# Attention passes of a graph network: VectorE and TensorE without a hardware loop, block numbers read one by one

### Which function is being tuned?

```python
def attention(x, src, dst, W, att_src, att_dst):      # 4 heads of 64 channels
    h = (x @ W).reshape(N, H, C)
    a_src = (h * att_src).sum(-1)
    a_dst = (h * att_dst).sum(-1)
    alpha = leaky_relu(a_src[src] + a_dst[dst], 0.2)
    m = segment_max(alpha, dst)
    e = exp(alpha - m[dst])
    denom = segment_sum(e, dst)
    return segment_sum(h[src] * (e / denom[dst])[:, :, None], dst)
...
x = layernorm(x + attention(...) + bias)              # layer 0
x = layernorm(x + perceptron_with_edge_sums(x))       # layer 1
x = layernorm(x + attention(relu(attention(x))))      # layer 2, biases left out here
x = layernorm(x + relational_sum(x, weights, edge_type, edge_weight))
```

### What was edited?

VectorE's and TensorE's hardware loops in the attention passes are replaced by a Python loop, so all 59 batches are written out. On VectorE the 15 reads at the head of a batch are replaced by one read per step, placed behind the add of the step before. TensorE's reads stay as they are, 15 at a time. ScalarE and the DMA queue keep their loops. The check `if n:` leaves out the wait for the first kept matrix in the first batch only.

```diff
                 PRODUCTS = {2: node_scores, 4: turn_scores, 6: turn_tops}
                 maxima(0)
-                with pe.Fori(0, LOOPS) as i:
-                    for b in range(SLOTS):
-                        turn(i * SLOTS + b, i, b)
-                for b in range(PEELED):
-                    turn(LOOPS * SLOTS + b, LOOPS, b, last=b == PEELED - 1)
+                for q in range(BATCHES):
+                    turn(q, q // SLOTS, q % SLOTS, last=q == BATCHES - 1)
...
-                        if not isinstance(n, int):
+                        if n:
 
                             dve.wait_ge(t01_kept, n * 16)
...
-                def turn(q, i, b, last=False):
+                def block_of(s):
+
+                    _, vals = nc.values_load_multi_w_load_instructions(
+                        g.block_of[0:1, s:s + 1], engines=[ENG.DVE], min_val=0,
+                        max_val=BLOCKS - 1, skip_runtime_bounds_check_because=SKIP)
+                    return vals[0]
+
+                def turn(q, i, b, blk, last=False):
 
 
                     w = Own(own, q * NCH + PRE)
-                    blk = blocks_of(q, ENG.DVE)
                     n, j, m = after(i, b)
                     for k in range(filled(q)):
...
-                        add(q, k, blk[k], w)
+                        add(q, k, blk, w)
+                        if q * K + k + 1 < STEPS:
+                            blk = block_of(q * K + k + 1)
                         if not last:
                             maxima(2 * k + 1, n, j, m, w)
                     assert w.n == NCH or last, w.n
+                    return blk
...
-                with dve.Fori(0, LOOPS) as i:
-                    for b in range(SLOTS):
-                        turn(i * SLOTS + b, i, b)
-                for b in range(PEELED):
-                    turn(LOOPS * SLOTS + b, LOOPS, b, last=b == PEELED - 1)
+                blk = block_of(0)
+                for q in range(BATCHES):
+                    blk = turn(q, q // SLOTS, q % SLOTS, blk, last=q == BATCHES - 1)
```

### Where does the old version spend its time?

One profiled execution on the slowest core, in us unless ns is written; L12 is line 12 of the kernel. 1 busy time (PEld: TensorE's weight loads), 2 busy tenths in 40 slices (PEclk: granted clock), 3 DMA queues, 4 the chain that ended last, 5 costly groups with the idle time before them and its releaser, 6 DMA issues. The chain is left out here.

```text
span 7567.1 us, 108191 instructions
## 1 busy us (share of the span) xinstructions
PE 4676.3 (62%) x17068; PEld 3360.1 (44%) x17069; DVE 4400.4 (58%) x15255; ACT 3077.4 (41%) x11915; POOL 4211.6 (56%) x4426
## 2 busy tenths in 40 slices
PE   4566666604444457677777557777769997444443
PEld 2344444403333346344444334444438886333332
DVE  2577777774444447677777657777772111545546
ACT  1566666600000004577777447777763332000000
POOL 0566666517777740667777247677740002777774
PEclk9777777757677778677777667777779998676776
DMA  4545554423333321444444344444444444333333
GB/s 110 149 139 143 145 142 141 126 89 105 105 105 105 104 76 65 128 126 128 129 128 130 104 128 127 126 131 127 127 116 160 164 169 143 105 104 105 105 104 94
DMA packets 446604, 918.31 MB, mean 121 GB/s; under 512 B 83769, under 2 KB 270406, under 8 KB 446182
## 3 DMA queue, kind: packets, MB, share of 16 engines
q0 software_dynamic: 211632, 594.38, 28.6%
q1 hardware_dynamic: 234565, 320.40, 12.9%
HBM read 721.94 MB, written 168.54 MB: 118 GB/s over the span
## 5 line engine op out<-in xcount | busy, mean ns | idle before, releaser
L714 POOL DMA_INDIRECT sb_a_rows<-gat_rows,sb_src_rows x2637 | 2524.4, 957 | 1757.5 <-issue 1237.3
L818 ACT ACTIVATE sb_a_rows<-sb_a_rows,sb_a_ex 128x65 f32<-128x65 f32 x10548 | 2546.4, 335 | 5.7
L785 PE MATMUL ps_a_psum<-sb_a_rows,sb_a_onehot 128*128 128x268 f32 x5274 | 2071.3, 540 | 454.2 <-DVE sb_a_onehot L830 281.4
L1069 PE MATMUL ps_a_psum<-sb_a_rows,sb_a_onehot 128*128 128x256 f32 x3516 | 1076.8, 476 | 1304.4 <-DMA sb_a_rows<-node_rows,sb_src_rows 724.4
L785 PEld LDWEIGHTS ps_a_psum<-sb_a_rows,sb_a_onehot 128*128 128x128 f32 x5274 | 1247.5, 259 | 1027.3 <-DVE sb_a_onehot L830 618.8
L1069 PEld LDWEIGHTS ps_a_psum<-sb_a_rows,sb_a_onehot 128*128 128x128 f32 x3516 | 829.1, 245 | 1552.5 <-issue 1323.2
L1056 POOL DMA_INDIRECT sb_a_rows<-relation_rows,sb_rel_rows x879 | 836.2, 951 | 1034.6 <-ACTq L1046 766.9
L1100 DVE TENSOR_TENSOR sb_sums<-sb_sums,ps_a_psum 128x256 f32 x1758 | 736.3, 419 | 767.0 <-PE ps_a_psum L1069 747.1
L830 DVE TENSOR_SCALAR sb_a_onehot<-sb_iota_f,sb_place 128x128 f32<-128x128 f32 x2637 | 766.8, 291 | 690.7 <-issue 611.4
L849 DVE TENSOR_TENSOR sb_sums<-sb_sums,ps_a_psum 128x268 f32 x2460 | 1060.5, 431 | 64.4 <-PE ps_a_psum L785 27.6
L1056 POOL DMA_INDIRECT sb_a_rows<-node_rows,sb_src_rows x879 | 834.5, 949 | 455.5 <-issue 267.6
(11 more groups left out here) (193 smaller groups left out, 3413.8 us busy)
## 6 DMA issues: line engine op xcount, KB each, us to landing
relation_rows<-sb_rel_out SPq DMA_DIRECT2D x98, 1024.0 KB, 4.4
sb_a_turned<-edge_to_node SPq DMA_DIRECT2D x118, 480.0 KB
sb_a_rows<-gat_rows,sb_src_rows POOLq DMA_INDIRECT x2637
sb_a_places<-places_in_block SPq DMA_DIRECT2D x59, 480.0 KB
edge_to_node<-sb_a_turned SPq DMA_DIRECT2D x59, 480.0 KB
gat_rows<-sb_p_rows SPq DMA_DIRECT2D x21, 938.0 KB, 4.4
sb_f_own_rows<-gat_rows SPq DMA_DIRECT2D x21, 938.0 KB
sb_a_rows<-node_rows,sb_src_rows POOLq DMA_INDIRECT x879
```

Of the source, the lines that this page charges most:

```text
L714: pool.indirect_dma_start(out=G[:, q % SLOTS, k, :], out_offset=None, in_=g.table, in_offset=bass.IndirectOffsetOnAxis(ap=g.rows[:, q * K ...
L785: nc.tensor.matmul(p_sum[:, k % OHS, 0:ROW], onehot[:, k % OHS, :], G[:, b, k, :], start=True, stop=True).then_inc(summed, 1)
L818: last = act.activation(part, part, ACT.Copy, scale=ex[:, b, k * HEADS + h:k * HEADS + h + 1])
L1069: nc.tensor.matmul(p_sum[:, k % OHS, 0:DIM], onehot[:, k % OHS, :], G[:, b, k, :], start=True, stop=True).then_inc(summed, 1)
```

### How fast was the old version?

| what | value |
|---|---|
| time, median of 3 (lowest to highest) | 7558.13 us (7557.36 to 7563.72) |
| the profiled execution: time, span | 7568.9 us, 7567.1 us |
| busy: TensorE, VectorE, ScalarE, GpSimd | 62%, 58%, 41%, 56% of the span |
| gathers of the attention passes (L714) | 2637, 957 ns each |
| one-hots (L830) | 2637, 291 ns each |
| adds to the sums (L849) | 2460, 431 ns each |
| weighting on ScalarE (L818) | 10548, 335 ns each |
| sums on TensorE (L785) | 5274 records, 540 ns each |

### What was predicted before the run?

VectorE's head stalls were taken as what the others wait for, with GpSimd's gathers nearly the bound afterwards. The passes' 62 + 62 + 151 = 275 us, 235 of it taken, gave 7558 - 235 = 7323 us, 8 in 10 between 7225 and 7480.

### What happened to the run time?

The edit saved 4.2% of the run time.

| | before | after |
|---|---|---|
| time, median (lowest to highest) | 7557.74 us (7555.5 to 7563.72) | 7240.4 us (7238.72 to 7241.37) |
| ratio, with its 95% interval | | 0.9579 (0.9562 to 0.9595) |
| profiled execution: time, span | 7568.9 us, 7567.1 us | 7239.65 us, 7237.7 us |
| VectorE idle ahead of the one-hots | 611.4 + 77.8 us | 35.7 + 1.2 us |
| GpSimd waiting for sums, ahead of gathers | 332.5 us | 11.5 us |

The change makes the kernel 317.3 us faster. VectorE's busy time is the same (4400.4 and 4409.2 us) and so is GpSimd's; what went is idle time, and nearly all of it lies in the three attention passes. The next stage's gathers, for instance, take the same time in both: 1668.1 to 2769.3 us before, 1522.6 to 2621.2 us after.

The account below looks back on a forecast made before the run.

Parts of the forecast that it names:

- VectorE's stops of 3.30 us at an ordinary head and 6.27 us at a turn: Attention batch heads: VectorE, which the others wait for, idles 3.30 us, or 6.27 us where its loop turns back.
- The sum of 3.3 us for each batch, 584 us: Attention passes: VectorE's stalls at heads that go, 177 x 3.3 = 584 us.
- A turn gives back 3 to 4 us: Attention heads where VectorE's loop turns back: removing the turn and head reads saves about 3 to 4 us each.
- An ordinary head gives only about 0.8 us: Heads without a turn: about 0.8 us back, since VectorE next needs node products that TensorE's own 15 reads delay.
- the second and third pass, put at 62 us each: Two attention passes: 20 x (0.8 + 0.8 + 3.7) = 106 us from heads, less 44 us for reads, each.
- nearly the whole 3.3 us a batch comes back, 151 us: First attention pass: TensorE's products wait for VectorE's head work, so nearer 3.3 us a batch, 195 - 44 = 151 us.
- A read costs 0.22 us, and 0.05 us a step stays exposed: VectorE's steps: a read of 3.30 / 15 = 0.22 us mostly hides behind a 0.43 us add, 0.05 us allowed.
- about 7225 us is the floor: GpSimd's gathers: it waited 332.5 us for sums and hardly more can be won, so about 7225 us at best.
- 235 us come off: Whole kernel: 235 of the 275 us taken, since some batches meet GpSimd's limit, 7558 - 235 = 7323 us.
- The sum of 275 us: Three attention passes together: 62 + 62 + 151 = 275 us, close under GpSimd's limit.
- the cap: GpSimd's total wait for sums, 332.5 us, as the limit on what can be won.
- The other side: VectorE's steps: reads expose 0.35 us in each of 2637, 923 us against 584 us, 7897 us; slower given chance 0.12.

### Why was the prediction right in direction and range, and low in size?

**The main cause.** VectorE stood still at the heads of batches, in reads of block numbers and in turns of its loop. Its one-hot matrices and adds, and with them TensorE's sums, came late, and GpSimd may gather into a slot only when the sums have read it. The idle time ahead of its one-hots fell from 611.4 + 77.8 us to 35.7 + 1.2 us. GpSimd, which issues one gather each 1.25 us, then no longer waited: 332.5 us before, 11.5 us after, 321.0 us less, beside the 317.3 us that the kernel gained (7557.74 to 7240.4 us). That these two are so near is partly luck: between first and last gathers the passes gained 292 us in the profiles, and most of the rest came behind a pass's last gather, where GpSimd limits nothing. The attention passes now run at the pace of the gathers. With one gather of 15 left out the changed kernel was 1.1% faster still, and with TensorE's reads spread as well, which removed 321 us of VectorE's waiting for node products, the time stayed where it was, as intervals of the ratios go (0.9554 against 0.9579).

**Which half of the change.** Mostly the writing out, and of VectorE alone. Written out with the 15 reads left at the head, the kernel gained 273 us, some 170 us of it by the turns (54 at about 3.1 us) and the rest by smaller stops. The reads moved behind the adds with the loops kept made it 160 us slower. Only together with the writing out do they add their share, 0.6%. TensorE's writing out is nearly nothing: alone it gave 21 us, and the change with TensorE back in its loop took 7255.92 us, ratio 0.9588 against 0.9579.

Point by point, with what the prediction said:

- *VectorE's stops of 3.30 us at an ordinary head and 6.27 us at a turn are what the others wait for, and they go.* Right. Both left the timeline. The sum of 3.3 us for each batch, 584 us, was too small: it left out the stops that the profile puts down to TensorE's sums. With them the trace has 611.4 + 77.8 = 689 us, 3.9 us for each of 177 batches.
- *A turn gives back 3 to 4 us.* Right in kind: written out but with the reads at the head, no idle stretch ahead of a one-hot was longer than 3.4 us, where there were ones of 7.1 us. The turn's own branch takes 68 ns in the sequencer's records, so the stop is what follows it: 2.8 to 3.6 us to the next record after each of the 54 turns back, each time with a packet of the trace's instruction queue in it, and 0.03 us without one where the loop ends. Another loop of VectorE turned back within 0.25 us and with no packet; when only longer code stood ahead of it, its turns took 2.7 to 3.4 us, each with a packet. So the stop comes with the fetching of code, and not with every turn. The Trainium skill, page "Runtime: NRT & Kernel Launch", section "Instruction fetch mechanics", says that a taken branch to a target outside the fetched window has to wait for its code to be fetched. The trace agrees, with those packets and with the extra 6.27 - 3.30 = 2.97 us at a turn. TensorE's own turns took 0.06 to 0.11 us.
- *An ordinary head gives only about 0.8 us, since VectorE then waits for TensorE's node products.* The wait did appear, from 46.4 us to 324.6 us in all. But 278 us more over 177 batches is 1.6 us a batch, which leaves 3.3 - 1.6 = 1.7 us of each head, twice the 0.8 us assumed. This is a term of the sum that was too small: the second and third pass, put at 62 us each, gained 74 and 79 us from first to last gather.
- *In the first pass TensorE's products wait for VectorE's work, so nearly the whole 3.3 us a batch comes back, 151 us.* The size was near and the reason was not. VectorE's wait for node products appeared there too, 97.0 us in 1000 us of the changed kernel's first pass, against 95.0 and 91.8 us in the others. The pass gained 138 us, since GpSimd had waited longest there, 150.6 of the 332.5 us.
- *A read costs 0.22 us, and 0.05 us a step stays exposed.* The 0.22 us is the share of one number in a read of fifteen (3386 ns). A read of one number takes 303 ns. Hidden it was nevertheless: the step from add to add is 0.64 us (the median of about 800) in the written-out kernel with the read in it and 0.64 us without it. What lengthened the step, from 0.58 us, is the writing out. So the size was near and its cause was another.
- *GpSimd can give back no more than 332.5 us, so about 7225 us is the floor.* The idea is right, and it was the best step: the gathers bound what the passes can gain. As a number it was near with some luck. Each of the 153 waits holds 0.30 us that stays, so the gathers could give back only about 332.5 - 46 = 287 us from first to last (292 us were measured, as the gathers' own time also fell by 7 us); and time behind the last gather of a pass is not under this limit. The kernel came within 16 us of 7225 us, and with TensorE's reads spread it gained 335 us, more than the 332.5 us.
- *Of that, 235 us come off.* Too little: 317.3 us did. The sum of 275 us, from the small ordinary heads, was cut once more for batches that meet GpSimd's limit, though the limit had already been drawn as a cap. By an estimate with 1.7 us a head the stops removed come to 177 x 1.7 + 54 x 3.0 = 463 us, well above the cap, and the cap itself was the forecast to make.
- *The other side: reads that hold back each step by 0.35 us, 7897 us.* This is real, but only in a loop. With the loops kept the step grew from 0.58 to 0.86 us, 0.28 us exposed, and the kernel took 7726.1 us. Written out it did not happen.

Why a loop exposes the read is not shown to the end. In the loop VectorE's sequencer also works out semaphore values and addresses in registers (records of 40 and 53 ns in the median at the add and at the one-hot), and written out these are constants. That fits a sequencer with no spare time in the loop and 0.3 us of it in a written-out step; no run took only the register work away. Nor is it shown why a written-out step is 0.06 us longer.

Not all of the 317 us can be laid out on VectorE. Its idle time at the one-hots fell by 652 us; the waits for node products and for gathered rows grew by 278 and 117 us; 19 us more went to the wait for the turned scores. That leaves 239 us, and the rest, 79 us, is in gaps of under 0.15 us, too short for the list of waits (175 us of them before, 97 us after).

### What carries over to other kernels?

When a stop on one engine goes, ask which engine was starved by it and how long that one waited in sum: here GpSimd's 332.5 us of waiting for sums came within 16 us of the gain, nearer than the sum over VectorE's own stops, though partly by luck. Take off what stays between two gathers, and add what lies behind the last one. Price a register read by its own record in the sequencer and by whether the sequencer has time to spare: 0.30 us behind an add cost nothing in code written out and 0.28 us a step in a hardware loop. Two changes that are one edit may have opposite signs alone: try the writing out first, and move the reads only then.

### What did the runs show of the hardware?

- A register read of 15 numbers took 3386 ns on VectorE and 3569 ns on TensorE, one of a single number 303 and 300 ns: 0.23 us a number in bulk, 0.30 us alone. The Trainium skill, page "Runtime: NRT & Kernel Launch", section "Instruction fetch mechanics", gives about 200 ns for each register, for loads from the chip's DRAM. These records, of reads from on-chip memory, lie somewhat above it.
- Turns of the loop had VectorE idle about 3 us more than ordinary heads (6.27 against 3.30 us), with a branch instruction of 68 ns and a packet of the instruction queue in each of the 54 stops; with VectorE written out over 59 batches no such stop was left, and GpSimd, written out from the start, was never idle for more than 0.3 us but for a wait in the stretches read above.
- A turn's cost hung on more than the turn: on where the code stands, as the one pair of kernels read here shows, and on the engine. The loop of layers 1 and 3 turned in at most 0.25 us on VectorE in the kernel before, and in 2.7 to 3.4 us, with the same body, when the attention loop ahead of it had grown by one read a step. TensorE's turns of the attention loop took 0.06 to 0.11 us.
- In the written-out kernel with the 15 reads at the head, stops of up to 3.4 us at the heads hardly delayed the gathers (38.4 us of waiting in all, 35.6 of it in the first pass), where in the loop, with up to 7.1 us in every third batch, GpSimd waited 332.5 us.
